# Two expert layers: weights applied before the store, scatters that add into three totals, shared expert in the routing stage, and D of the scan on TensorE

### Which function is being tuned?

```python
# the selective scan (512 channels, 16 states)
deltaA = exp(delta[..., None] * A)
BX = delta[..., None] * Bm[:, :, None, :] * xc[..., None]
hs = scan(h = deltaA * h + BX)
y = einsum('bldn,bln->bld', hs, Cm) + Dp * xc
out = y * silu(z) @ W_out.T

# expert layer 0: 64 experts, 6 per token, at most 128 rows per expert
weights = take(softmax(xf @ gate_w.T), idx)
yb[e] = (silu(xb[e] @ w1[e].T) * (xb[e] @ w3[e].T)) @ w2[e].T
y[tok] += yb * weights            # then + silu(x @ ws1.T) * (x @ ws3.T) @ ws2.T

# expert layer 1: 64 experts, 8 per token, no cap, weights scaled to a sum of 2.5
y[tok] += (silu(x[tok] @ we_gate[e]) * (x[tok] @ we_up[e])) @ we_down[e] * w
```

### What does the change do?

In the routing stages the tiles are normalised through four buffers instead of two, the choice of experts is made by halves of 8 tiles, the first units of the shared expert are computed there, and layer 0's expert weights of the first 16 blocks are loaded. The scores (in layer 1 scaled) are stored behind each row in DRAM, so a gathered row is 320 numbers instead of 256 and carries its weights. In the block stages VectorE multiplies by the weight when it takes the result from PSUM, and GpSimd scatters it with an addition to one of three arrays in token order (block b to array b mod 3), waiting for that array's previous scatter. The arrays are cleared in the first stage; rows without a token go to 128 spare rows. Buffers per block and the loops' rounds grow from 8 to 16. The combining stages load the three arrays in four groups of four tiles and add them to X. In the scan, delta times x is multiplied on GpSimd and copied to PSUM by ScalarE, and D times x is a matrix product with a diagonal matrix, added in PSUM.

```diff
+NSUM = 3
...
-            mm = pe.matmul(psy[:, k % 2, :], ident[:, :], h[:, u % HB, j, :], start=(nq == 0 and j == 0),
+            if nq == 0:
+                pe.wait_ge(sem("ddiag"), NCH)
+                pe.matmul(psy[:, k % 2, :], ddiag[:, c, :], xc[:, g % 2, c, :], start=True, stop=False)
...
+        def inputs(g, c):
+            k = NCH * g + c
...
+            q.tensor_tensor(dx[:, :], delta[:, c, :], xc[:, g % 2, c, :], ALU.mult).then_inc(sem("dx"), 1)
...
-            v.tensor_tensor(pdx[:, k % 2, :], delta[:, c, :], pdx[:, k % 2, :], ALU.mult).then_inc(sem("dx"), 1)
...
-            v.scalar_tensor_tensor(psy[:, k % 2, :], xc[:, g % 2, c, :], Dp[:, c:c + 1], psy[:, k % 2, :], ALU.mult, ALU.add
...
-    R = 8
+    totals = [d[f"y{layer}{n}"] for n in range(NSUM)]
+    R, XR = 16, 4
+    UNITS = NSB * NG
+    FIRST, SECOND = (3, 8) if capped else (2, 4)
...
+        for t in range(NT):
+            sp.wait_ge(rs("xr"), t + 1)
+            sp.dma_start(xn[P * t:P * t + P, 0:D], xr[:, t % XR, :]).then_inc(rs("xr_stored", t % XR), 16)
+        if capped:
+            for j in range(R):
+                expert_weights(sp, j, j)
...
+        sp.dma_start(xn[:, D:D + E].rearrange("(t p) e -> p t e", p=P), sc[:, :, :]).then_inc(rs("scores_stored"), 16)
...
+        chosen(0)
+        chosen(1)
...
         def rows(b):
             j, n = b % R, b // R
             if n:
-                g.wait_ge(xs("xb", j), 16 * n)
-                g.wait_ge(xs("xb_used", j), n)
+                g.wait_ge(xs("yb", b % 2), (b - R) // 2 + 1)
+                g.wait_ge(xs("y_added", (b - R) % NSUM), 16 * ((b - R) // NSUM + 1))
             g.indirect_dma_start(out=xb[:, j, :], out_offset=None, in_=xn,
                                  in_offset=bass.IndirectOffsetOnAxis(ap=tok[:, b:b + 1], axis=0)).then_inc(xs("xb", j), 16)
 
         def outputs(b):
-            j, n = b % R, b // R
+            s, n = b % NSUM, b // NSUM
             g.wait_ge(xs("yb", b % 2), b // 2 + 1)
-            g.indirect_dma_start(out=y, out_offset=bass.IndirectOffsetOnAxis(ap=dest[:, b:b + 1], axis=0), in_=yb[:, j, :],
-                                 in_offset=None, bounds_check=T * K - 1, oob_is_err=False).then_inc(xs("y_stored", j), 16)
+            if n:
+                g.wait_ge(xs("y_added", s), 16 * n)
+            g.indirect_dma_start(out=totals[s], out_offset=bass.IndirectOffsetOnAxis(ap=dest[:, b:b + 1], axis=0), in_=yb[:, b % R, :],
+                                 in_offset=None, compute_op=ALU.add).then_inc(xs("y_added", s), 16)
 
         for b in range(NB_):
             rows(b)
-            if capped and b >= LAG:
+            if b >= LAG:
                 outputs(b - LAG)
...
-        def store(p, j):
-            u = j % 2
-            a.wait_ge(xs("yb", u), used(p, j) + 1)
-            a.dma_start(y.rearrange("(b p) d -> b p d", p=P)[bass.ds(R * p + j, 1)].rearrange("o p d -> (o p) d"), yb[:, j, :]).then_inc(xs("y_stored", j), 16)
...
-            v.tensor_copy(yb[:, j, :], psyy[u][:, 0:D]).then_inc(xs("yb", u), 1)
+            v.tensor_scalar(yb[:, j, :], psyy[u][:, 0:D], xb[:, j, bass.ds(b + D, 1)], None, ALU.mult).then_inc(xs("yb", u), 1)
...
+        for g in range(NG):
+            for s in range(NSUM):
+                sp.dma_start(yg[:, g, s, :, :], totals[s].rearrange("(t p) d -> p t d", p=P)[:, 4 * g:4 * g + 4, :]).then_inc(cs("yg", g), 16)
...
-            for k in range(K):
-                g.indirect_dma_start(out=yg[:, u, k, :], out_offset=None, in_=y,
-                                     in_offset=bass.IndirectOffsetOnAxis(ap=gslot[:, t, k:k + 1], axis=0)).then_inc(cs("yg", u), 16)
...
-            for k in range(K):
-                ins = v.scalar_tensor_tensor(xt, yg[:, u, k, :], wts[:, t, k:k + 1], xt, ALU.mult, ALU.add)
...
+            for s in range(NSUM):
+                v.tensor_tensor(xg, xg, yg[:, g, s, :, :], ALU.add).then_inc(cs("summed"), 1)
+                v.wait_ge(cs("summed"), NSUM * g + s + 1)
```

More of the change, by code:

```diff
@@ L44 @@
 HB0 = 64
-SLOTS0 = E * CAP0
 NB1 = T * K1 // P + E
-SLOTS1 = NB1 * P
+NSUM = 3
 HK = 16
@@ L247, in stage_mla @@
         oT = sb("oT", [P, 2, 8, P])
-        NCL = 16
-        clear = sb("clear", [P, T * K0 * D // (P * NCL)])
-        y_clear = d["y0"].rearrange("(n p r) d -> n p (r d)", n=NCL, p=P)
+        NCL = 2
+        clear = sb("clear", [P, (T + P) * D // (P * NCL)])
+        y_clear = [d[f"y{layer}{n}"].rearrange("t d -> (t d)").rearrange("(m p f) -> m p f", m=NCL, p=P)[m]
+                   for layer in range(2) for n in range(NSUM) for m in range(NCL)]
         psk = ps("psk", [P, 4, 512])
@@ L417, in _ @@
             def _(sp):
-                for n in range(NCL):
-                    if n < NT - 3:
-                        sp.wait_ge(sem("x_added"), n + 1)
+                for n in range(len(y_clear)):
+                    sp.wait_ge(sem("x_added"), n + 1)
                     sp.dma_start(y_clear[n], clear[:, :]).then_inc(sem("y_clear"), 16)
-                sp.wait_ge(sem("y_clear"), 16 * NCL)
+                sp.wait_ge(sem("y_clear"), 16 * len(y_clear))
             @block.gpsimd
@@ L911, in piece @@
                         a.activation(z[:, r, :], psw[:, s, :], ACT.Copy).then_inc(sem("psw_free", s), 1)
+                    elif name == "I":
+                        k = NCH * g + r
+                        a.wait_ge(sem("dx"), k + 1)
+                        if k >= 2:
+                            a.wait_ge(sem("scan"), NQ * (k - 1))
+                        a.activation(pdx[:, k % 2, :], dx[:, :], ACT.Copy).then_inc(sem("pdx"), 1)
                     elif name == "G":
@@ L982, in _ @@
                         v.tensor_scalar(cdiag[:, c, k, :], ident[:, :], convw[:, c, k:k + 1], None, ALU.mult).then_inc(sem("cdiag"), 1)
+                for c in range(NCH):
+                    v.tensor_scalar(ddiag[:, c, :], ident[:, :], Dp[:, c:c + 1], None, ALU.mult).then_inc(sem("ddiag"), 1)
                 v.wait_ge(sem("A_exp"), 1)
@@ L1056, in stage_moe @@
     NSB = len(SBW)
-    xn, y = d[f"xn{layer}"], d[f"y{layer}"]
-    R = 8
-    with st.ctx:
[L1061 to L1065, removed]
+    xn = d[f"xn{layer}"]
+    totals = [d[f"y{layer}{n}"] for n in range(NSUM)]
+    R, XR = 16, 4
+    UNITS = NSB * NG
+    FIRST, SECOND = (3, 8) if capped else (2, 4)
@@ L1066, in stage_moe @@
+    with st.ctx:
+        tok, dest = sb("tok", [P, NB_], U32), sb("dest", [P, NB_], U32)
         ebrow = sb("ebrow", [1, NB_], U32)
         ws13, ws2 = sb("ws13", [P, KD, 2, SI]), sb("ws2", [P, NSB, D])
+        xnT = sb("xnT", [P, KD, T])
+        sgs, hs = sb("sgs", [P, 2, GT]), sb("hs", [P, NSB, T])
         w2all = None if capped else sb("w2all", [P, E, D])
-        sc = sb("sc", [P, NT, E])
-        oh = sb("oh", [P, NT, K, E], BF16)
-        slotf = sb("slotf", [P, NT, K])
+        w13 = sb("w13", [P, R, KD, sum(CW)]) if capped else None
+        w2 = sb("w2", [P, R, NHB, D]) if capped else None
+        x = Stage(nc, f"m{layer}x")
+        xs = x.sem
@@ new lines, in shared_products, with shared_silu @@
+        def shared_products(pe, m, gate, up):
+            g, n = m // NSB, m % NSB
+            for k2, out in enumerate((gate, up)):
+                for k in range(KD):
+                    mm = pe.matmul(out[0:SBW[n]], ws13[:, k, k2, P * n:P * n + SBW[n]], xnT[:, k, GT * g:GT * g + GT],
+                                   start=(k == 0), stop=(k == KD - 1))
+            mm.then_inc(rs("gu"), 1)
+        def shared_silu(a, m, gate):
+            a.wait_ge(rs("gu"), m + 1)
+            if m >= 2:
+                a.wait_ge(rs("hs"), m - 1)
+            w = SBW[m % NSB]
+            a.activation(sgs[0:w, m % 2, :], gate[0:w], ACT.Silu).then_inc(rs("sgs"), 1)
@@ L1076, in stage_moe, with shared_gated @@
+        def shared_gated(v, m, up):
+            g, n = m // NSB, m % NSB
+            w = SBW[n]
+            v.wait_ge(rs("sgs"), m + 1)
+            v.tensor_tensor(hs[0:w, n, GT * g:GT * g + GT], sgs[0:w, m % 2, :], up[0:w], ALU.mult).then_inc(rs("hs"), 1)
         with r.ctx:
@@ L1104, in stage_moe @@
             atb = r.sb("atb", [P, HQ, NA], F16)
[L1105 to L1109, removed]
+            psT = [r.ps(f"psT{n}", [P, 512]) for n in range(2)]
             psl = r.ps("psl", [P, NT, E])
@@ L1113, in stage_moe, with gate_up @@
             table = psc[:, 0:8, :].rearrange("p t e -> p (t e)")[:, 0:NA]
+            def gate_up(m):
+                if m != FIRST:
+                    q = (psl, pst)[m % 2]
+                    return [q[:, 8 * n:8 * n + 8, :].rearrange("p t e -> p (t e)") for n in range(2)]
+                return [psT[n][:, :] for n in range(2)]
             def by_scalar(n):
-                return capped or n % ACT3 == ACT3 - 1
+                return n % 3 != 2 if capped else n % 3 == 2
             def act_count(n):
-                return n if capped else n // ACT3
+                return sum(by_scalar(i) for i in range(n))
```

(191 more changed lines are left out.)

343 lines of the change are left out of this document (142 added, 201 removed).

### What does the profiler show before the change?

How to read it: one execution, slowest core, us unless ns; L and a number is a source line. 1 busy time by engine, 2 the same in 40 slices (tenths; PEclk the granted TensorE clock), 3 DMA queues, 4 the chain that set the end, 5 groups by cost and what they waited for, 6 DMA issues and landing times. The chain is left out here.

```text
span 2540.2 us, 40021 instructions
## 1 busy us (share of the span) xinstructions
PE 1939.8 (76%) x11306; PEld 1320.5 (52%) x11307; DVE 1616.5 (64%) x3487; ACT 1052.5 (41%) x3039; POOL 1184.9 (47%) x983
## 2 busy tenths in 40 slices
PE   5699967888887555998868999787644899998410
PEld 5378833343433142776436888576531678786200
DVE  6599719999999957333845777456579333332643
ACT  1467537656565234443126777433225322222000
POOL 1488606666666501675004555355300545543576
PEclk9699988999999965999968999899955899999755
DMA  7212213303030011985320111000040789999333
GB/s 217 76 66 78 94 44 120 116 18 118 16 119 15 0 58 50 267 252 169 123 81 27 33 35 31 28 1 1 20 159 1 238 277 276 278 262 220 113 115 105
DMA packets 163387, 274.39 MB, mean 108 GB/s; under 512 B 28674, under 2 KB 95339, under 8 KB 163060
## 3 DMA queue, kind: packets, MB, share of 16 engines
q1 hardware_dynamic: 108788, 186.31, 23.2%
q0 software_dynamic: 24320, 58.81, 8.9%
q10 hardware_dynamic: 30144, 27.62, 3.2%
HBM read 223.03 MB, written 56.90 MB: 110 GB/s over the span
## 5 line engine op out<-in xcount | busy, mean ns | idle before, releaser
L965 POOL TENSOR_TENSOR b_h<-b_h,b_bcb 128x1024 f32<-128x1024 f32 x128 | 301.7, 2357 | 183.0 <-DVE b_h L1007 182.1
L833 PE MATMUL b_psy<-b_h,ident 128*128 128x512 f32 x512 | 261.7, 637 | 102.2 <-POOL b_h L965 101.8
L1398 POOL DMA_INDIRECT m1x_xb<-scratch_xn,m_tok x192 | 181.4, 945 | 335.8 <-PE m1x_psx L1425 168.8
L1007 DVE TENSOR_TENSOR_SCAN b_h<-b_dA,b_pbx 128x1024 f32<-128x1024 f32 x128 | 292.6, 2286 | 4.4
L833 PEld LDWEIGHTS b_psy<-b_h,ident 128*128 128x128 f32 x512 | 92.7, 196 | 256.2 <-POOL b_h L965 151.8
L1496 DVE TENSOR_TENSOR m1x_hT<-m1x_sg,m1x_psh 128x128 f32<-128x128 f32 x192 | 55.2, 287 | 258.0 <-ACT m1x_sg L1467 258.0
L1436 PE MATMUL m1x_psh<-m1x_xe,m1x_w 128*128 128x128 f32 x1536 | 210.1, 281 | 10.3 <-DMA m1x_w<-in_m_w 10.0
L934 ACT ACTIVATE b_dA<-b_delta,b_A 128x504 f32<-128x504 f32 x256 | 167.5, 706 | 109.2 <-DVE b_h L1007 100.2
L1436 PEld LDWEIGHTS m1x_psh<-m1x_xe,m1x_w 128*128 128x128 f32 x1536 | 189.9, 195 | 17.7 <-issue 7.5
L1760 POOL TENSOR_TENSOR x_s<-x_s,x_rs 128x1024 f32<-128x1024 f32 x64 | 121.1, 1893 | 134.2 <-DVE x_rs L1927 134.1
L1461 ACT ACTIVATE m1x_xe<-m1x_psx 128x256 f32<-128x256 f32 x192 | 73.6, 383 | 265.7 <-DVE m1x_yb L1506 255.4
(11 more groups left out here) (419 smaller groups left out, 4563.6 us busy)
## 6 DMA issues: line engine op xcount, KB each, us to landing
m1x_w<-in_m_w SPq DMA_DIRECT2D x192, 256.0 KB, 4.1
b_bcb<-scratch_bc_rows SPq DMA_DIRECT2D x64, 512.0 KB, 4.7
scratch_y<-m1x_yb ACTq DMA_DIRECT2D x192, 128.0 KB, 4.1
m0x_w<-in_m_w SPq DMA_DIRECT2D x64, 368.0 KB
scratch_y<-a_clear SPq DMA_DIRECT2D x16, 768.0 KB, 3.2
m0c_yg<-scratch_y SPq DMA_DIRECT2D x16, 768.0 KB, 4.5
a_c<-in_ctxT SPq DMA_DIRECT2D x16, 512.0 KB, 3.7
m0x_w<-in_m_w SPq DMA_DIRECT2D x64, 128.0 KB
```

What stands on the lines that cost most here:

```text
L833: mm = pe.matmul(psy[:, k % 2, :], ident[:, :], h[:, u % HB, j, :], start=(nq == 0 and j == 0), stop=(nq == NQ - 1 and j == CQ - 1))
L965: q.tensor_tensor(hs, hs, bcb[:, 1, CQ * nq:CQ * nq + CQ], ALU.mult).then_inc(sem("hc"), 1)
L1007: v.tensor_tensor_scan(h[:, u % HB].rearrange("p j n -> p (j n)"), dA[:, u % DB].rearrange("p j n -> p (j n)"), pbx[:, :, :].rearrange("p ...
L1398: g.indirect_dma_start(out=xb[:, j, :], out_offset=None, in_=xn, in_offset=bass.IndirectOffsetOnAxis(ap=tok[:, b:b + 1], axis=0)).then_inc ...
```

### How long did it take before?

| what | value |
|---|---|
| median time, 3 runs | 2538.85 us |
| the profiled execution's own time, and its span | 2541.86 us, 2540.2 us |
| busy: TensorE, VectorE, ScalarE, GpSimd | 76%, 64%, 41%, 47% of the span |
| TensorE's granted clock, mean | 0.876 |
| m1r, VectorE's 16 normalisations: four of the last | start at 1847.51, 1848.10, 1850.17, 1850.78 us |
| m0r: last list step on VectorE, then first product of a block | 1002.48, 1016.68 us |
| m1c: first gather's start, last gather landed | 2363.90, 2532.41 us |
| loads: m0c's results, m1x's weights | 16 of 768 KB, 192 of 256 KB |

### What happened to the run time?

The edit cost 1.9% of the run time.

The changed kernel takes 2588.25 us (median of 8 runs, 2584.93 to 2591.34) against 2538.88 us before (median of 8 runs): 1.0192 of the time before, 95% interval 1.018 to 1.0204. It is slower by 49 us.

A forecast was written before the change was run, and what follows sets the result against it. The kernel was taken as a string of stages, each change priced in its own stage: 140 + 45 + 7 + 22 + 38 - 130 = 122 us less, 2416 us; predicted 2415 us, range 2365 to 2475.

The forecast's parts named there:

- the cost of a block in the second layer: Second layer's block stage: scatter added to each gather, 2.7 us per block, about 520 us, taken as plus 130.
- The same term in the first layer: First expert layer's blocks: the longer loop rounds give back about 7 us.
- the stage's length before: Second layer's blocks before the change: GpSimd's busy time, waits for TensorE and issue gaps sum to 408 us.
- The strongest way to be slower: Expert blocks: adding scatters landing in 12 us or more make 4 us per block, about 2690 us; slower 0.07.
- The combining stages: Ends of both expert layers: plain loads and additions save 140 us in the last stage, 45 in the first layer.
- The routing stages: Both routings: deeper buffers, preloaded weights and halves should take off about 38 us.
- The scan: Scan stage: VectorE loses two 512-element operations per chunk, 16 times each, minus 22 us.

### Why was the prediction wrong?

**The main cause.** The kernel became slower because the second expert layer's 192 blocks each got a second indirect transfer on GpSimd, an adding scatter, which holds GpSimd for 1.59 us. Before, GpSimd issued one gather per block (0.95 us and a gap of 0.30) and a block took 384 / 192 = 2.0 us, with TensorE busy for 356 of 384 us and the DMA engines at 0.91. After, GpSimd's 1.59 + 0.99 + two gaps of 0.30 make 3.18 us, and the stage takes 614.6 us. With the addition alone left out of the scatters the kernel took 2450 us (stage 496.5); with the second layer's gather alone moved to a plain load on SyncE 2408 us (stage 436); with the second layer alone put back 2498 us (stage 385). Against the 230 us lost there stand 146 us saved in the same layer's combining stage.

**The step that failed first: the cost of a block in the second layer.** The prediction took the first layer's plain scatter, 1.02 us, for the adding one and made 2.7 us per block, 520 us for the stage, plus 130 in all, of which about 10 were for the adding. For two plain transfers that was near enough: without the addition the stage takes 496.5 us. But an adding scatter costs GpSimd 0.6 us more, 116 us over 192 blocks, and this term came out at plus 230. The same term in the first layer was forecast at minus 7 and measured plus 14 (193 to 207 us); with the addition left out it is 186, minus 7. The adding form by itself takes the kernel out of the forecast range of 2365 to 2475 us: without it the 2450 us lie inside. A smaller slip stood in the stage's length before: the prediction added a gap of 0.30 us behind every gather to the waits for TensorE and got 408 us, where the stage took 384.

**How the miss adds up.** Forecast was 122 us less, and the profiled execution took 50 us more, 172 apart. The second layer's blocks make 101 of them (231 against 130), the routing stages 41, the first layer's blocks 21, the scan 9 and the pauses between stages 10; the combining stages gave 10 more than forecast. So the blocks alone, 122 us, would have eaten up the gain, and the routing's missing gain is what makes the kernel clearly slower.

**The strongest way to be slower was looked for in the wrong place.** The prediction saw the addition's risk in its landing: each array's scatter waits for the previous one, and a landing of 12 us would cost 4 us per block. The changed kernel has 0.9 us of scatters' waits for such landings in the whole stage; a scatter landed a median of 3.9 us after its start. The slowness came from the issue itself, which holds up everything behind it in GpSimd's order. The Trainium skill (Perfetto Trace Analysis, DMA Instruction — SWDGE (GPSIMD)) says that the bar of such a transfer ends when the last descriptor has been generated and not when the data has moved. The trace agrees: the gather's bar is 0.99 us, its data lands a median of 3.8 us after the issue. (A descriptor is the written order for one piece of a transfer.)

**The combining stages were right.** Forecast minus 140 and minus 45, measured minus 146 (172.9 to 26.5 us) and minus 49 (93.2 to 44.6), or minus 141 and minus 46 with the pauses at their ends. In the first layer some luck helped: it was put at 77 us before and 33 after, both some 12 to 16 us too short, and only the difference came out.

**The routing stages gave nothing.** Forecast minus 38 for both; measured minus 3 (104.4 to 101.3 us) and plus 6 (144.6 to 150.9). In the second layer the waits before VectorE's 16 normalisations did fall, from 16.6 to 6.9 us (first line before, second after):

```profile
L134 DVE TENSOR_SCALAR m1r_xs<-X,m1r_mean,m1r_rstd 128x256 f32 x16 | 6.5, 413 | 16.6 <-DMA scratch_xn<-m1r_xs 15.0 <-issue 0.9 <-DVE m1r_rstd L107 0.6
L1313 DVE TENSOR_SCALAR m1r_xr<-X,m1r_mean,m1r_rstd 128x256 f32<-128x256 f32 x16 | 6.2, 411 | 6.9 <-PE m1r_psT L1206 5.7 <-DMA scratch_xn<-m1r_xr 1.0
```

But VectorE is busy for most of this stage, and its busy time rose from 117.8 to 128.3 us: the weights' scaling takes 4.1 us there, the shared expert's products 2.8, and there are more and shorter instructions. New waits of 5.8 us (TensorE's ranks) and 4.1 us (the shared expert's SiLU) took the place of the old ones. The sum had counted the waits removed and not the work moved in. The weights loaded ahead in the first layer count in its block stage: from the first gather's start to VectorE's first product of a block it took 12.9 us before (1003.8 to 1016.7) and 9.3 after (990.6 to 999.9).

**The scan gained a little over half.** Forecast minus 22, measured minus 13 (568.9 to 556.3 us). VectorE's two operations that left were 11.7 and 10.8 us, 22.5 together, as forecast. But waits came back in their place. The gating product that follows the sum waits 18.1 us for TensorE, where it and the removed addition together had waited 13.2 (the first two lines are of before, the last of after):

```profile
L1015 DVE SCALAR_TENSOR_TENSOR b_psy<-b_xc,b_Dp,b_psy 128x512 f32<-128x512 f32 x16 | 11.7, 734 | 6.3 <-PE b_psy L833 6.3
L1020 DVE TENSOR_TENSOR b_yz<-b_z,b_psy 128x512 f32<-128x512 f32 x16 | 11.0, 687 | 6.9 <-PE b_psw L823 6.4
...
L1029 DVE TENSOR_TENSOR b_yz<-b_z,b_psy 128x512 f32<-128x512 f32 x16 | 10.8, 673 | 18.1 <-PE b_psw L824 10.9 <-PE b_psy L837 7.1
```

In all, VectorE's busy time in the scan fell by 20.3 us (492.3 to 472.0), and its idle time rose by 7.7.

### What carries over to other kernels?

Before work is moved to an engine that issues indirect transfers, add up that engine's issue times per step, gaps included, and compare them with the pace of the loop: here 3.18 us against 2.0. Give an indirect transfer that adds a measured time of its own and don't take that of one that copies: here 1.59 us against 0.99 to 1.02. A saving at the end of a layer is easily paid back by a cost per block: here 128 gathers left the end of the layer, and 192 adding scatters came into its blocks, where GpSimd's order became the limit.

### What did the runs show of the hardware?

An adding scatter of 128 rows of 1 KB took 1.59 us of GpSimd's time and a plain one into the same arrays 0.99 us. They also differ in packets. The pages' lines on packets and on the software queue (packets, MB, share of 16 engines' span), first the changed kernel:

```profile
DMA packets 166741, 275.14 MB, mean 106 GB/s; under 512 B 28834, under 2 KB 103556, under 8 KB 164868
q0 software_dynamic: 51968, 82.87, 17.5%
```

and the kernel whose scatters don't add:

```profile
DMA packets 142165, 275.14 MB, mean 112 GB/s; under 512 B 28834, under 2 KB 70788, under 8 KB 140292
q0 software_dynamic: 27392, 82.87, 11.8%
```

The bytes are the same; the adding form has 24576 packets more, which over 256 scatters is 96 each. It has 32768 more under 2 KB and 8192 fewer between 2 and 8 KB, 128 and 32 per scatter: every row of 1 KB goes in a packet of its own where plain ones go by fours. Whether the added 0.6 us on GpSimd is the making of these packets was not tried. The Trainium skill (DMA: Bandwidth & Descriptors, Anatomy of one DMA — SWDGE (gpsimd) path) calls the generation of descriptors small and variable and says "You can emit a lot of descriptors before the incremental cost shows up". No run here counts descriptors; if the added time is their generation, the cost shows at 128 rows in the adding form. What is measured is 0.6 us per scatter, and 138 us of the kernel's time (2588 to 2450).

Landing was a limit only where scatters came faster. With one adding scatter every 3.2 us over three arrays, the waits for the previous one were 0.9 us in 192 blocks; with one every 2.27 us, in the kernel whose second layer gathers by plain loads, they were 45 us, and a scatter landed a median of 5.8 us after its start.
